# Second expert layer: a row buffer for each expert, and weighted results added to one row per token

### Which function is being tuned?

```python
def _L1_ffn_ref(hidden_states, router_w, w1, b1, w2, b2, sw1, sb1, sw2, sb2):
    ...
        gates = jax.nn.softmax(logits, axis=-1)
        idx1 = jnp.argmax(gates, axis=-1)
        mask1 = jax.nn.one_hot(idx1, nE, dtype=gates.dtype)
        idx2 = jnp.argmax(gates * (1.0 - mask1), axis=-1)
        mask2 = jax.nn.one_hot(idx2, nE, dtype=gates.dtype)
        pos1 = jnp.cumsum(mask1, axis=0) - mask1
        mask1 = mask1 * (pos1 < capacity)
        pos2 = jnp.cumsum(mask2, axis=0) - mask2 + jnp.sum(mask1, axis=0, keepdims=True)
        mask2 = mask2 * (pos2 < capacity)
        g1 = jnp.sum(gates * mask1, axis=-1)
        g2 = jnp.sum(gates * mask2, axis=-1)
        denom = jnp.maximum(g1 + g2, jnp.finfo(gates.dtype).eps)
        g1, g2 = (g1 / denom, g2 / denom)
    ...   # combine: g1 and g2 at each token's two (expert, position) slots; dispatch: combine > 0
    capacity = min(max(MIN_CAP, math.ceil(TOP_K * CAP_FACTOR * N / E)), N)   # 560, for N = 1792, E = 8
    combine, dispatch = _top2_gating(x @ router_w, capacity)
    expert_in = jnp.einsum('nec,nh->ech', dispatch, x)
    hmid = jax.nn.silu(jnp.einsum('ech,ehf->ecf', expert_in, w1) + b1[:, None, :])
    expert_out = jnp.einsum('ecf,efh->ech', hmid, w2) + b2[:, None, :]
    y = jnp.einsum('nec,ech->nh', combine, expert_out)
    shared = jax.nn.silu(x @ sw1 + sb1) @ sw2 + sb2
    return (y + 0.1 * shared).reshape(B, S, h)

# reference: six residual layers on x [32, 56, 128]
x = x + _L0_attn_ref(norm(x), ...)        # decaying retention
x = x + _L0_xattn_ref(norm(x), ctx, ...)  # ctx [32, 1500, 128]
x = x + _L0_ffn_ref(norm(x), ...)         # 8 experts, dense
x = x + _L1_attn_ref(norm(x), ...)        # causal, rotary
x = x + _L1_xattn_ref(norm(x), ctx, ...)  # 16 heads
x = x + _L1_ffn_ref(norm(x), ...)         # above
```

### What was edited?

- Each expert has its own row buffer; all eight loads are issued together, when the scatter has landed.
- Column D+1 of a row carries the gate value of its token and choice. VectorE multiplies by it where it copies an expert's results out of PSUM. GpSimd's transfers add them to one row per token in DRAM, and those of expert e wait for those of expert e-1. Empty slots carry weight 0 and the index of one of 640 spare rows.
- The last mixing takes one row per token and one diagonal matrix, of the inverse of the two gates' sum, and has four buffers.
- GpSimd no longer rounds an activation or splits the weights of the last three experts: ScalarE rounds, VectorE subtracts.
- In the causal attention the empty rows are written with these indices. In the head attention the two sums over a head's columns become one matmul of 112 columns; one constant goes.

```diff
@@ -71,11 +71,9 @@
     out["spread_sum"] = ((p[:, None] // 32 == p[None] // 32) & (nine[:, None] == 9 * of[None] + 8)) * 1.0
-    out["spread_sum4"] = ((p[:, None] // 32 == p[None] // 32) & (nine[:, None] == 8)) * 1.0
     out["minus_ident"] = -np.eye(128)
     out["slot_base"] = np.tile(float(CAPACITY) * np.arange(E) - SLOTS, (128, 1))
-    token = np.arange(TT)[None] * 128 + p[:, None]
-    out["token_id"] = np.concatenate([token, NT + token], axis=1)
+    out["token_id"] = np.arange(TT + 5)[None] * 128.0 + p[:, None]
     out["own_chunk"] = (p[:, None] - 96 == np.arange(8)[None]) * 1.0
@@ -1445,15 +1444,17 @@
             def _(sp):
-                sp.wait_ge(emptied, 2)
-                sp.dma_start(g.slot_rows.rearrange("(n p) c -> p n c", p=128), spread(g.empty[:], 1, SLOTS // 128)).then_inc(cleared, 16)
-                sp.dma_start(g.token_rows.rearrange("(n p) c -> p n c", p=128), spread(g.empty[:, 0:D], 1, 2 * TT)).then_inc(cleared, 16)
-                sp.wait_ge(cleared, 32)
+                sp.wait_ge(emptied, 3)
+                for n in range(5):
+                    sp.dma_start(g.slot_rows.rearrange("(m n p) c -> n p m c", p=128, n=5)[n], spread(empty[:, n], 1, SLOTS // 640)).then_inc(cleared, 16)
+                sp.dma_start(g.token_rows.rearrange("(n p) c -> p n c", p=128), spread(empty[:, 0, 0:D], 1, TT + 5)).then_inc(cleared, 16)
+                sp.wait_ge(cleared, 16 * 6)
...
             def _(pool):
-                nc.gpsimd.memset(g.empty[:, 0:D], 0.0).then_inc(emptied, 1)
-                nc.gpsimd.memset(g.empty[:, D:XW], 1.0).then_inc(emptied, 1)
+                nc.gpsimd.memset(empty[:, :, 0:D], 0.0).then_inc(emptied, 1)
+                nc.gpsimd.memset(empty[:, :, D + 1:XW], 0.0).then_inc(emptied, 1)
+                nc.gpsimd.tensor_copy(empty[:, :, D].bitcast(mybir.dt.int32), c_["token_id"][:, TT:TT + 5]).then_inc(emptied, 1)
                 nc.gpsimd.tensor_copy(unit[:], c_["ident"]).then_inc(laid, 1)
@@ -1735,8 +1736,7 @@
                     logged.wait(pe, q - 1)
-                    nc.tensor.matmul(g.bank(MISC)[:, 0:L], c_["spread_sum"], on[:, 0, :], start=True, stop=True)
-                    sum_out.inc(nc.tensor.matmul(g.bank(MISC)[:, L:2 * L], c_["spread_sum4"], on[:, 1, :], start=True, stop=True))
+                    sum_out.inc(nc.tensor.matmul(g.bank(MISC)[:, 0:2 * L], c_["spread_sum"], on[:].rearrange("p n i -> p (n i)"), start=True, stop=True))
@@ -1966,7 +1966,7 @@
                 dve.wait_ge(norm.logged, CH)
-                v.memset(g.bank(PV), 0.0).then_inc(cleared, 1)
+                v.memset(g.bank(PV), 1.0).then_inc(cleared, 1)
                 for c in range(CH):
@@ -2131,9 +2131,7 @@
         self.step(dve, v.tensor_scalar(self.row[:, 4, :], self.row[:, 4, :], EPS32, None, ALU.max))
-        self.step(dve, v.reciprocal(self.row[:, 7, :], self.row[:, 4, :]))
-        for k in range(2):
-            v.tensor_tensor(self.share[:, k], self.row[:, 5 + k, :], self.row[:, 7, :], ALU.mult).then_inc(self.shared, 1)
+        v.reciprocal(self.inverse[:], self.row[:, 4, :]).then_inc(self.shared, 1)
@@ -2160,13 +2158,13 @@
         b1, shared_b2 = sb("b1", [128, N, FT + 1]), sb("shared_b2", [128, 1])
-        rows = [sb(f"rows{u}", [PART, 5, XW]) for u in range(3)]
+        rows = [sb(f"rows{e}", [PART, 5, XW]) for e in range(E)]
         eh, el = ([sb(f"{n}{u}", [128, CAPACITY], F32R) for u in range(2)] for n in ("eh", "el"))
...
         ow = [sb(f"ow{u}", [PART, 5, D]) for u in range(2)]
-        back = [sb(f"back{u}", [128, 2, 4, D]) for u in range(2)]
+        back = [sb(f"back{i}", [128, 4, D]) for i in range(4)]
         sent = g.wide[:].rearrange("p k (t c) -> p k t c", c=XW)
-        lots = g.wide[:].rearrange("p k x -> p (k x)")[:, 0:2 * TT * D].rearrange("p (k t i) -> p k t i", k=2, t=TT)
+        lots = g.wide[:].rearrange("p k x -> p (k x)")[:, 0:TT * D].rearrange("p (t i) -> p t i", t=TT)
         norm = Normal(g, ctx, "n6", [(g.w[f"HWo{n}"][:], g.spare[:, n, :]) for n in range(2)], g.obias[:, 0:1], early=3)
@@ -2204,19 +2199,13 @@
                         sp.wait_ge(sent_all, 16 * 2 * TT)
-                        for e in range(3):
+                        for e in range(E):
                             sp.dma_start(rows[e][:], g.slot_rows[e * CAPACITY:(e + 1) * CAPACITY].rearrange("(n p) c -> p n c", p=PART)).then_inc(rows_in[e], 16)
-                for e in range(3, E):
-                    sp.wait_ge(out_sent[e - 3], 16 * 5)
-                    sp.dma_start(rows[e % 3][:], g.slot_rows[e * CAPACITY:(e + 1) * CAPACITY].rearrange("(n p) c -> p n c", p=PART)).then_inc(rows_in[e % 3], 16)
-                for e in range(E - 3, E):
+                for e in range(E):
                     sp.wait_ge(out_sent[e], 16 * 5)
                 for i, (a, b) in enumerate(GROUPS):
-                    if i >= 2:
-                        sp.wait_ge(joined, i - 1)
-                    for k in range(2):
-                        source = g.token_rows[k * NT + a * 128:k * NT + b * 128].rearrange("(t p) d -> p t d", p=128)
-                        sp.dma_start(back[i % 2][:, k, 0:b - a, :], source).then_inc(back_in[i % 2], 16)
+                    source = g.token_rows[a * 128:b * 128].rearrange("(t p) d -> p t d", p=128)
+                    sp.dma_start(back[i][:, 0:b - a, :], source).then_inc(back_in[i], 16)
                 for i, (a, b) in enumerate(GROUPS):
@@ -2227,8 +2216,6 @@
                     for k in range(2):
-                        if k == 0 and s >= SETS:
-                            pool.wait_ge(down, FT * (s - SETS)) if s > SETS else pool.wait_ge(down0, UN)
                         pool.sem_inc(rounding, 1)
@@ -2239,15 +2226,17 @@
                     nc.gpsimd.tensor_tensor(chunk(xl, c), chunk(g.xn, c), chunk(xh, c).bitcast(F32), ALU.subtract).then_inc(x_low, 1)
-                nc.gpsimd.tensor_copy(sent[:, :, :, D].bitcast(mybir.dt.int32), c_["token_id"].rearrange("p (k t) -> p k t", k=2)).then_inc(named, 1)
-                nc.gpsimd.memset(sent[:, :, :, D + 1], 0.0).then_inc(named, 1)
+                nc.gpsimd.tensor_copy(sent[:, :, :, D].bitcast(mybir.dt.int32), spread(c_["token_id"][:, 0:TT], 1, 2)).then_inc(named, 1)
                 for i, (a, b) in enumerate(GROUPS):
...
                     nc.gpsimd.tensor_tensor(ring0(hl, j), ring0(hf, j), ring0(hh, j).bitcast(F32), ALU.subtract).then_inc(low0_pool, 1)
-                pool.wait_ge(named, 2)
+                for k in range(2):
+                    pool.wait_ge((pick.one, pick.two)[k], 1)
+                    nc.gpsimd.tensor_copy(sent[:, k, :, D + 1], pick.row[:, 2 + k, :]).then_inc(named, 1)
+                pool.wait_ge(named, 3)
                 pool.wait_ge(rows_doubled, len(GROUPS))
@@ -2257,23 +2246,14 @@
                     pool.wait_ge(out_kept, e + 1)
+                    if e:
+                        pool.wait_ge(out_sent[e - 1], 16 * 5)
                     for n in range(5):
-                        nc.gpsimd.indirect_dma_start(out=g.token_rows, out_offset=bass.IndirectOffsetOnAxis(ap=rows[e % 3][:, n, D:D + 1].bitcast(mybir.dt.int32), axis=0),
-                                                     in_=ow[e % 2][:, n, :], in_offset=None, bounds_check=2 * NT - 1, oob_is_err=False).then_inc(out_sent[e], 16)
+                        nc.gpsimd.indirect_dma_start(out=g.token_rows, out_offset=bass.IndirectOffsetOnAxis(ap=rows[e][:, n, D:D + 1].bitcast(mybir.dt.int32), axis=0),
+                                                     in_=ow[e % 2][:, n, :], in_offset=None, bounds_check=NT + 639, compute_op=ALU.add).then_inc(out_sent[e], 16)
...
                 for e in range(E):
-                    j = FT * e
-                    pool.wait_ge(made, j + 1)
-                    if e >= 1:
-                        pool.wait_ge(down, j + 1 - FT)
-                    pool.sem_inc(rounding, 1)
-                    nc.gpsimd.tensor_copy(ring(hh, j), ring(hf, j)).then_inc(high_pool, 1)
-                    if e >= 2:
-                        send(e - 2)
-                    if e in (0, 2, 3):
-                        split((6, None, 7, 8)[e])
-                send(E - 2)
-                send(E - 1)
+                    send(e)
@@ -2315,14 +2295,14 @@
                 def turn(e):
-                    pe.wait_ge(rows_in[e % 3], 16 * (e // 3 + 1))
+                    pe.wait_ge(rows_in[e], 16)
                     if e == 0:
...
                         mm = nc.tensor.transpose(g.ps[:, 2:4, :].rearrange("p a b -> p (a b)")[:, n * PART if n < 4 else 512:(n * PART if n < 4 else 512) + PART],
-                                                 rows[e % 3][:, n, 0:D], c_["ident"][0:PART, 0:PART])
+                                                 rows[e][:, n, 0:D], c_["ident"][0:PART, 0:PART])
                     mm.then_inc(turned, 1)
@@ -2382,13 +2361,11 @@
                 turn_out(E - 1)
-                pe.wait_ge(lots_made, 2)
+                pe.wait_ge(lots_made, 1)
```

(60 more changed lines are left out.)

### Where does the old version spend its time?

One profiled execution on the slowest core, in us unless ns is written; L12 is line 12 of the kernel. 1 busy time (PEld: TensorE's weight loads), 2 busy tenths in 40 slices (PEclk: granted clock), 3 DMA queues, 4 the chain that ended last, 5 costly groups with the idle time before them and its releaser, 6 DMA issues. The chain is left out here.

```text
span 1672.0 us, 43242 instructions
## 1 busy us (share of the span) xinstructions
PE 1462.6 (87%) x16125; PEld 1130.5 (68%) x16125; DVE 1039.0 (62%) x1686; ACT 820.5 (49%) x1283; POOL 687.5 (41%) x752
## 2 busy tenths in 40 slices
PE   8988998999999977699999999999999999736444
PEld 4545665789999555377777777777777777525444
DVE  4334544777877476667777777777777774533222
ACT  5553332423232355366666666666666666623221
POOL 2300000677877455444444334444433341564423
PEclk9879999999999997999999999999999999867777
DMA  2165992131100401665555566655556652221002
GB/s 76 26 162 163 250 237 71 38 124 64 60 35 10 100 2 39 140 148 132 132 132 130 139 147 147 137 131 131 132 131 147 147 129 57 78 65 51 25 25 83
DMA packets 72886, 174.45 MB, mean 104 GB/s; under 512 B 14989, under 2 KB 44286, under 8 KB 72800
## 3 DMA queue, kind: packets, MB, share of 16 engines
q1 hardware_dynamic: 67936, 157.78, 38.6%
q10 hardware_dynamic: 2688, 11.78, 2.4%
q0 software_dynamic: 2176, 3.71, 0.7%
HBM read 87.65 MB, written 9.56 MB: 58 GB/s over the span
## 5 line engine op out<-in xcount | busy, mean ns | idle before, releaser
L2008 DVE TENSOR_REDUCE hat_tops<-banks 128x1 f32<-128x500 f32 x672 | 441.7, 676 | 152.5 <-PE banks L1753 152.4
L1881 ACT ACTIVATE hat_pb<-banks 125x896 f32<-125x896 f32 x384 | 340.2, 916 | 228.1 <-PE banks L1772 224.2
L1753 PE MATMUL banks<-hat_kh,hat_qm 128*128 128x500 f32 x672 | 298.5, 461 | 3.8 <-DVE hat_tops L2008 3.5
L1772 PEld LDWEIGHTS banks<-hat_q,hat_k 128*125 128x125 f32 x1536 | 219.7, 189 | 76.2 <-issue 33.7
L1772 PE MATMUL banks<-hat_q,hat_k 128*125 128x224 f32 x1536 | 250.7, 286 | 17.6 <-ACT hat_pb L1881 9.3
L1950 POOL CAST hat_kh<-hat_kf 128x500 fp32r<-128x500 f32 x96 | 58.5, 610 | 401.7 <-ACT hat_kf L1894 386.3
L1763 PE MATMUL banks<-hat_pb,hat_vs 125*27 125x168 f32 (+1 forms) x6144 | 166.9, 261 | 0.1
L1763 PEld LDWEIGHTS banks<-hat_pb,hat_vs 125*27 125x27 f32 (+1 forms) x6144 | 132.1, 98 | 44.0 <-issue 24.4
L1753 PEld LDWEIGHTS banks<-hat_kh,hat_qm 128*128 128x128 f32 x672 | 127.7, 191 | 40.8 <-DVE hat_tops L2008 25.5
L1316 ACT ACTIVATE ffn_rg<-banks 128x448 f32<-128x448 f32 x128 | 69.9, 546 | 165.8 <-PE banks L1249 165.6
L1956 POOL TENSOR_TENSOR hat_kl<-hat_kf,hat_kh 128x500 fp32r<-128x500 f32 x96 | 117.8, 1254 | 3.4 <-DMA hat_k<-hat_kh 3.4
(11 more groups left out here) (341 smaller groups left out, 2825.1 us busy)
## 6 DMA issues: line engine op xcount, KB each, us to landing
hat_k<-hat_kh SPq DMA_DIRECT2D x256, 187.5 KB, 4.7
hat_ct<-ctxT SPq DMA_DIRECT2D x32, 750.0 KB, 6.2
hat_k<-hat_kl SPq DMA_DIRECT2D x128, 187.5 KB, 4.5
ctx_cx<-ctx SPq DMA_DIRECT2D x32, 672.0 KB
ctx_cd<-ctxT ACTq DMA_DIRECT2D x15, 750.0 KB, 8.9
ffn_cb<-expert_weights SPq DMA_DIRECT2D x8, 896.0 KB, 4.4
moe_raw<-Mw SPq DMA_DIRECT2D x18, 256.0 KB, 4.1
ctx_cx<-ctx SPq DMA_DIRECT2D x32, 78.0 KB
```

The source lines that it names most:

```text
L1753: peak_out.inc(nc.tensor.matmul(g.bank(PK + m % 2)[:, 0:SB], qm[u][:].rearrange("p h i -> p (h i)")[:, r * 128:r * 128 + 128], kh[u][:, c ...
L1772: mm = nc.tensor.matmul(g.bank(2 * (t % 2) + j // 2)[0:SW, (j % 2) * QW:(j % 2 + 1) * QW], k3[u][:, j, t * SW:(t + 1) * SW], q3[u][:, j, : ...
L1881: exped.inc(nc.scalar.activation(pb[t % 6][:].rearrange("p (n i) -> p n i", n=2), g.ps[0:SW, 2 * (t % 2):2 * (t % 2) + 2, 0:2 * QW], ACT.E ...
L2008: peaked.inc(v.tensor_reduce(tops[:, r, n:n + 1], g.bank(PK + m % 2)[:, 0:SB], AX_X, ALU.max))
```

### How long did it take before?

| what | value |
|---|---|
| median of 3 runs | 1674.88 us (1669.63 to 1683.95) |
| profiled execution, its time and its span | 1673.79 us, 1672.0 us |
| granted TensorE clock, mean of the span | 0.937 |
| busy over the span: PE, DVE, ACT, POOL | 1462.6, 1039.0, 820.5, 687.5 us |
| last scatter into slot_rows issued, first row transposes start | 1497.45 us, 1503.39 us |
| last matmul of the experts, end of the last result transfer's issue | 1641.34 us, 1652.75 us |
| 1654 to 1672 us: mixing, adding, storing | 18 us |
| head attention (757 to 1423 us): PE waits on ACT, 31 times | 8.8 us |
| its two small sums, L1738 and L1739, near 1406 us, 32 such pairs | 0.33 us and 0.39 us |

### What was expected?

The prediction took the last stage to be bound by waits for row buffers, then by TensorE or GpSimd. It summed 50 + 6 + 4 - 1 = 59 us of gain to about 1615 us, range 1598 to 1638.

### What happened to the run time?

New time over old: 0.9739, so faster.

The changed kernel takes 1633.73 us (median of 4 runs, 1630.47 to 1635.61), against 1677.56 us for the kernel before, measured beside it (1669.63 to 1683.95). The ratio is 0.9739, with a 95% interval of 0.9691 to 0.9786: 44 us, or 2.6%, faster. It was forecast faster, at 1615 us.

A forecast was written before the change was run, and what follows sets the result against it.

The forecast's parts named there:

- the wait for row buffers sets the period: Last stage: eight routed experts spaced by a row buffer, not TensorE; 56.6 us of TensorE's wait falls to five later experts.
- the new period would be 10 us, with GpSimd at 8.5 to 9.5 us: Experts, a buffer each: period set by TensorE (about 10 us) or GpSimd (8.5 to 9.5 us); gain 50 us.
- plus some for the add: GpSimd's period: unsized allowance for adding, on top of 5 x 1.25 us of transfers and 2.0 us of landing.
- The rival of about 5 us for each adding transfer: Experts' sends: about 5 us per adding transfer instead of 1.25, period 27 us, end about 1750 us; slower kernel 0.04.
- TensorE's "about 10 us" for an expert: Experts: TensorE's part of the new period, from 9.96 us busy in 21 us at a granted clock of 0.74.
- ordering costs up to 4 us behind the last matmul: After the experts' last matmul: the sends stay, with up to 4 us more for the ordering.
- ScalarE and VectorE can take GpSimd's work: Experts: rounding, casts and remainders add a little over 1 us per expert to each engine; both stay under 9 us.
- the end gains 6 us: The end, 18 us long: half its loads and matmuls and the wait for reused buffers go, gaining 6 us.
- one sum instead of two in the head attention saves 4 to 5 us: Head attention: one small sum per pass instead of two saves about 0.15 us x 32, 4 to 5 us.

### Why the direction was right and the gain too large

**The main cause.** The time was won by the row buffers. Before, the rows of expert e were loaded only when the results of expert e-3 had landed, so experts came 20.5 us apart and TensorE waited 81.8 us for rows, of which it waits 24.0 us still (for the scatter ahead of expert 0). The kernel before with eight row buffers and nothing else of the change takes 1621.8 us, ratio 0.9698 to the kernel before (1671.4 us beside it); the changed kernel with three row buffers again takes 1684.1 us, ratio 1.0074, a little slower than the kernel before.

**That the wait for row buffers sets the period: right.** It was read from the chain, and the two runs just named, the buffers alone added and alone taken away, show it from both sides.

**That the new period would be 10 us, with GpSimd at 8.5 to 9.5 us: wrong.** This is the step that failed. It took the old 1.25 us between two transfers and 2.0 us of landing for the adding transfers too, "plus some for the add". (It also took 1595.86 us for the start of the last transfer of a send; that is the fourth, and the fifth starts at 1597.11 us, so the sum had one spacing too many and nothing for the time from a landing to the next send, about 0.8 us. These two nearly cancel.) Measured, adding transfers come 1.76 us apart at best, land in 3.1 us, and about 0.8 us pass before the next send starts; first transfers of a send last up to 3.93 us. The last period is 11.0 us with nothing else running: 7.06 us from the first to the fifth transfer's start, 3.13 us of landing, 0.83 us to the next start. The first send began at 1517.18 us and the eighth at 1604.93 us, seven periods of 12.5 us on average. With the adding replaced by plain writes in the same order (which leaves out the sum) the kernel takes 1600.9 us, and the stretch of the experts 92.5 instead of 120.6 us, with sends about 9 us apart: GpSimd's 8.5 to 9.5 us hold for transfers that do not add. So 28 us went into the adding. The rival of about 5 us for each adding transfer, with a slower kernel, did not come either: the median is 1.46 us.

**That the time still lay in the range: in part luck.** The forecast gained 59 us, the two profiled executions differ by 43.3 us. Against it are the 28.1 us of the adding and 1.4 us at the end. For it are two errors the other way. TensorE's "about 10 us" for an expert was its busy time at a mean granted clock of 0.74; with plain writes the results come about 9.0 us apart (with only the row buffers added, 26 us of this stretch have a clock of 1.00), and the stretch of the experts gained 58.0 us where 49 were forecast. And 8.8 us were gained ahead of the experts where 4 were forecast, of which only 3.5 us have a cause that was found. (28.1 + 1.4 - 9.0 - 4.8 = 15.7 us, the difference of 59 and 43.3.)

**That ordering costs up to 4 us behind the last matmul: wrong.** The forecast had the landing in the period, but expected the sends to keep up with TensorE. From the experts' last matmul to the first load of token rows 28.0 us pass, against 10.6 us before. With two tables in turn, so that a send need not wait for the one just before it, the experts' stretch was 14.6 us shorter (1617.5 us in all, without the odd experts' results at the end). The sends of experts 6 and 7 alone outlast TensorE's work by over 20 us: from 1594 to 1615 us it is busy 0.00 us. With one table the kernel keeps the order. The Trainium skill, in DMA: Bandwidth & Descriptors, Rules for kernel authors, says that an adding transfer reads its target and writes it later with nothing holding the bytes in between, so that the semaphore of the earlier one must be waited for; no run here tried it without.

**That ScalarE and VectorE can take GpSimd's work: right.** In the 13 us from 1557 to 1570 us they are busy 5.78 and 5.59 us. It seems to be worth something of its own: with only the row buffers added GpSimd kept its rounding, VectorE waited 14.4 us for it, and the experts' stretch took 101.4 us; with all of the change but plain writes it took 92.5 us.

**That the end gains 6 us: nearly.** It gained 4.6 us, 13.5 instead of 18.1 us. Kernels with the new end took 12.7 to 13.5 us for it, the kernel before with eight row buffers 18.9 us.

**That one sum instead of two in the head attention saves 4 to 5 us: nearly.** From its first to its last such sum the stage takes 662.8 instead of 666.3 us, 3.5 us less; the three other kernels with one sum take 661.7 to 662.1 us and the one with two sums 666.5 us. The changed kernel also reaches this stage 3.7 us earlier. No run shows a part of the change behind that: up to there the kernel before and the one with eight row buffers alone are the same, and reach it at 756.8 and 751.4 us; the changed kernel, the one with three buffers again and the one with plain writes are the same, and reach it at 753.1, 750.2 and 749.0 us. Executions of the same code thus differ by up to 5.4 us there.

### What carries over to other kernels?

When a buffer is held until its indices have been used by a later transfer, the load behind it inherits a full chain of compute, issue and landing; before anything else is changed, count how many such buffers are needed to break it. Moving a sum into adding transfers made each one dearer here where it is issued (1.46 instead of 0.95 us), slower to land (3.1 instead of 2.3 us), and tied it to the send before: price all three, and multiply by the number of transfers, before the queue that issues them becomes the only path. Here 2.6% was won by a bundle in which one part alone gave 3.0%; a change that mixes parts should be measured part by part. (The two intervals overlap; the traces tell them apart: the experts' stretch and the end together take 120.3 us with the row buffers alone and 134.1 us in the changed kernel.) The other parts were not all a loss: without the adding, the whole bundle took 1600.9 us, less than the 1621.8 us of the row buffers alone. That run leaves out the sum and is no kernel to keep; eight row buffers with GpSimd's rounding moved away and the old two rows per token were not tried.

### What did the runs show of the hardware?

- Adding is paid on GpSimd: 1.46 us instead of 0.95 us for a transfer of 112 rows of 512 bytes, with 6016 instead of 2176 packets for the same 4.16 MB on the queue that carries these transfers and the scatter, and 3.1 instead of 2.3 us to landing.
- An indirect transfer can take longer on GpSimd while VectorE works on two SBUF operands. VectorE and GpSimd in the kernel after, 1543 to 1549 us (start us, us, engine and line, idle before in brackets), from the timelines of the two engines:

```profile
1543.32 0.82 DVE L2502 TENSOR_TENSOR moe_ow<-banks,moe_rows 112x640 f32<-112x640 f32 x1 [1.02 <-DMA token_rows<-moe_ow,moe_rows]
1544.06 1.28 DVE L2465 TENSOR_TENSOR moe_wl<-moe_raw,moe_wh 128x512 fp32r<-128x512 f32 x2
1545.26 1.39 DVE L2490 TENSOR_TENSOR moe_hl<-moe_hf,moe_hh 128x560 fp32r<-128x560 f32 x2
1547.19 0.80 DVE L2496 TENSOR_SCALAR moe_ot<-banks,moe_b 128x560 f32<-128x560 f32 x1 [0.55 <-PE banks L2140]
```

```profile
1544.05 3.93 POOL L2252 DMA_INDIRECT token_rows<-moe_ow,moe_rows  x1 [2.51 <-DMA token_rows<-moe_ow,moe_rows]
1548.28 1.46 POOL L2252 DMA_INDIRECT token_rows<-moe_ow,moe_rows  x1 [0.31 <-issue]
```

The transfer that starts with the two weight remainders and the two activation remainders (2.67 us of work from two SBUF operands) takes 3.93 us, 2.47 us more than the 1.46 us that all take once VectorE is idle. The kernel before with eight row buffers shows the same with plain writes: a transfer of 3.71 us, 2.77 us above the usual 0.94 us, beside the 2.02 us of the diagonal matrix and a remainder of 0.74 us. It is no fixed rule of the traces: in the changed kernel the transfer at 1562.25 us takes 1.46 us although VectorE makes a remainder of 0.74 us from 1563.03 us, and the one at 1517.18 us is 1.69 us longer beside some 2.5 us of such work. The Trainium skill, in GPSIMD Engine Reference, Key points, has GpSimd and VectorE contend for shared SBUF interfaces when a VectorE instruction has two SBUF inputs; the trace agrees for the two long transfers, and not for the one at 1562.25 us. No run took VectorE's work away from beside the transfers, so the cause is argued from the timing and not shown.
